# Two re-ordered hand-overs in a fused macaron block: the second normalisation, and the second half of the last FFN

## Chip, cores and metric

One Trainium2 chip, 8 cores. Each core runs the same program on its own sequence (256 tokens of width 128, fp32) and exchanges nothing with the others. The metric is the device time in microseconds of the slowest core; before the change it was 55.63 (median of 3 runs, 55.56 to 55.83).

## The reference

```python
x = x + 0.5 * ffn(layernorm(x))      # expand 128 -> 512, butterfly, gelu, butterfly, contract 512 -> 128
x = x + attention(layernorm(x))      # 16 heads of 8, causal, softmax, the heads summed through WO
x = x + 0.5 * ffn(layernorm(x))      # the same weights again
```

`x` is (8, 256, 128). The layernorm has no gain or bias. Both butterflies are linear, so the kernel folds them into the two FFN weight matrices once, at its start, and then every FFN is two dense products with a gelu between.

## The kernel before

The 256 tokens of a core are two halves of 128 (`u` = 0, 1). Every stage is written out by hand for each engine, and the order on an engine is the order in which its block of code issues; semaphores join the engines. There is no scheduler.

**Around the second normalisation** (the one ahead of attention) each half goes through the same hand-overs. VectorE adds the FFN's result to the residual (`residual`, line 721), takes its moments (`stats`, lines 608 and 614); GpSimd takes the power -1/2 (`rstd_half`, line 369); VectorE writes the normalised half (`normalise`, line 618). TensorE transposes it (`transposed_x`, line 865), ScalarE copies it from PSUM into `XNT` (`copy_xnt`, line 444), and TensorE multiplies it by the weights: `keys(n)` (line 951) and `queries(n)` (line 955) give heads 0 to 7 of half n, `keys_second(u)` (line 959) the keys of heads 8 to 15, and `values(u)` (line 962) the values. ScalarE writes a rounded key tile `KS` with the bias (`high_k`, line 507); VectorE writes the remainder into its lower 64 partitions (`low_k`, line 734: partitions 64 to 127); the same pair for the queries is `high_q` and `low_q` (lines 512 and 741). Copies of `KS` masked by head go to `KM`, one per head; they are shared out among VectorE (line 750), ScalarE (line 520), GpSimd (line 420) and, for heads 12 to 15, DMAs.

**Attention** runs in 13 steps, each of up to four heads: `scores(i)` on TensorE (line 1000 puts the mask into PSUM, line 1003 adds the scores), `maxima(i)` on VectorE (line 762), `exps(i)` on ScalarE (line 540), `transposed_p(i)` on TensorE (line 1024), a copy of it, and the product with the values (line 1042). On TensorE `scores(0)` stands behind everything of the second half. On VectorE `maxima(0)` stands behind the second half's `low_k`, `low_q` and masks. Both orders matter below.

**The second FFN** works per half: four `up` matmuls (line 910), four gelus (line 492), and four `down` matmuls (line 919) summed in one bank; then the residual (line 721) and a DMA of that half to the output. CHUNKS sets in what order the four chunks go. The second half's transpose stands between the first half's second and third `down`, and ScalarE copies it from PSUM behind the first half's four gelus.

`warm(n)` issues n matmuls of ones against ones (128x512, bf16) whose result nothing reads; they keep TensorE busy in its waits. `WARM_LN` holds how many stand at each place.

An fp32 matmul appears in the trace as two weight loads and two passes, so `up` and `down` rows count two for each call.

Of the kernel before, what the change touches and what calls it, by code (L numbers as in the profile page):

```python
# [13 lines left out]
S, D, H = 256, 128, 16  # L14
DH = D // H
HID = 4 * D
C = HID // D
# [12 lines left out]
for n, (u, g) in enumerate(UNITS):  # L30
# [1 line left out]
    STEPS += [(n, range(a, b)) for a, b in zip(cuts, cuts[1:])]  # L32

BOTH = (0, 1)
MASKS = {"vector": [(0, (0,)), (1, (0,)), (0, (1,)), (1, (1,))],
         "scalar": [(2, (0,)), (3, (0,)), (2, (1,)), (3, (1,))],
         "gpsimd": [(h, (half,)) for half in range(2) for h in (4, 5, 6, 7)] + [(h, BOTH) for h in (8, 9, 10, 11)]}
BY_DMA = range(12, 16)
DMAS = 2 * len(BY_DMA)

# [16 lines left out]
FOLD_AFTER = 5  # L57
OT_ON_VECTOR = LAST - 2
WARMUP = 11
WARM_LN = (5, 1, 2)  # L60
WARM_END = (1, 2)
DIAGONALS = [(half, c, a) for half in range(2) for c in range(2) for a in range(2)]
CHUNKS = [2 * a + c for c in range(2) for a in range(2)]
# [57 lines left out]
def build(nc, x, tables, w_exp, w_con, w_qk, w_v, w_o, cols, rows, out):  # L121
    ctx = ExitStack()
    with ctx:
# [3 lines left out]
        def sem(name):  # L127
            return ctx.enter_context(nc.semaphore(name))
# [92 lines left out]
        xn_act = sem("xn_act")  # L221
        xnt_done = sem("xnt_done")
        xnt_ready = sem("xnt_ready")
        inside_ready = sem("inside_ready")
        e_up_ready = sem("e_up_ready")
        e_both_ready = sem("e_both_ready")
# [207 lines left out]
        def _(act):  # L434
# [7 lines left out]
            def copy_xnt(n, u, sign=1.0):  # L442
                act.wait_ge(xnt_done, U * n + u + 1)
                act.activation(XNT[:, u * 128:(u + 1) * 128], XNT_BANK[n][u][:, 0:128], ACT.Copy, scale=sign).then_inc(xnt_ready, 1)
# [64 lines left out]
            def high_q(n):  # L509
                a, at = KQ_OF[n]  # L510
                act.wait_ge(qkv_done, Q_DONE[n])
                act.activation(QP[:, a, 0, at], Q_AT[n], ACT.Identity, bias=BQS[:, a:a + 1]).then_inc(q_high, 1)

            def masked_k(wanted):

                at = slice(wanted[0] * 128, (wanted[-1] + 1) * 128)
                act.wait_ge(k_low, wanted[-1] + 1)
                for h, halves in MASKS["scalar"]:
                    if halves == wanted:
                        act.activation(KM[:, h, at], KS[:, 0, at], ACT.Copy, scale=HM[:, h:h + 1]).then_inc(km_act, 1)  # L520
# [2 lines left out]
            act.wait_ge(biases_ready, 1)  # L523
            high_k(0)
            high_q(0)
            copy_xnt(1, 1)
            masked_k((0,))
            high_k(1)
            high_q(1)
            masked_k((1,))  # L530
# [52 lines left out]
            copy_xnt(2, 0, -1.0)  # L583
            for k in range(C):
                gelu(1, 0, k)
            copy_xnt(2, 1)
            for k in range(C):
                gelu(1, 1, k)

# [1 line left out]
        def _(dve):  # L591
# [6 lines left out]
            def stats(n, halves):  # L598

                for u in halves:  # L600
                    moments(n, u)
                for u in halves:
                    aggregate(n, u)
# [12 lines left out]
            def normalise(n, u):  # L616
                dve.wait_ge(rs_ready, U * n + u + 1)
                dve.tensor_scalar(XN[:, u, :], X[n][:, u, :], MV[:, u, 0:1], RS[:, u:u + 1],
                                  ALU.subtract, ALU.mult).then_inc(xn_ready, 1)
# [97 lines left out]
            def residual(n, u, ps, done, dst, ready):  # L717

                dve.wait_ge(xb_ready, U * n + u + 1)
                dve.wait_ge(*done)  # L720
                dve.tensor_tensor(dst[:, u, :], XB[n][:, u, :], ps[:, 0:D], ALU.add).then_inc(ready, 1)

            for u in range(U):
                residual(0, u, FFN_DOWN[0][u], (down_done, u + 1), X[1], x_ready)
                stats(1, [u])
            for u in range(U):
                normalise(1, u)

            def low_k(n):

                a, at = KQ_OF[n]
                low = slice(HALF_ROWS, D)
                dve.wait_ge(k_high, n + 1)
                dve.scalar_tensor_tensor(KS[low, a, at], K_AT[n][low, :], COL[low, COL_BK + a:COL_BK + a + 1],  # L734
                                         KS[low, a, at].bitcast(F32), ALU.add, ALU.subtract).then_inc(k_low, 1)

            def low_q(n):

                a, at = KQ_OF[n]
                dve.wait_ge(q_high, n + 1)  # L740
                dve.scalar_tensor_tensor(QP[:, a, 1, at], Q_AT[n], BQS[:, a:a + 1], QP[:, a, 0, at].bitcast(F32),
                                         ALU.add, ALU.subtract).then_inc(q_low, 1)

            def masked_k(wanted):

                at = slice(wanted[0] * 128, (wanted[-1] + 1) * 128)
                dve.wait_ge(k_low, wanted[-1] + 1)
                for h, halves in MASKS["vector"]:
                    if halves == wanted:
                        dve.tensor_scalar(KM[:, h, at], KS[:, h // HPS, at], HM[:, h % HPS:h % HPS + 1], None, ALU.mult).then_inc(km_dve, 1)  # L750

            dve.wait_ge(biases_ready, 1)
            for n in range(U):
                low_k(n)
                low_q(n)
                masked_k((n,))

            def maxima(i):

# [39 lines left out]
            for i in range(len(STEPS) + 1):  # L799
                if i < len(STEPS) - 1:  # L800
                    maxima(i)
                if i == 0:
                    dve.wait_ge(qkv_done, V_DONE)
                    dve.tensor_tensor(VS[:, :, :, 0:DH], V_AT.rearrange("p (u h d) -> p u h d", u=U, d=DH),
                                      ROW[:, ROW_BV, :].rearrange("p (h d) -> p h d", d=DH).unsqueeze(1).to_broadcast([128, U, H, DH]),
                                      ALU.add).then_inc(v_ready, 1)
                    low_k(2)
                n = unit_ends(i - FOLD_AFTER)
                if n == 4:

                    copy_p(i - 2)
                    zh(n)
                elif n is not None:
                    zh(n, lambda: copy_p(i - 2))
                elif i == len(STEPS):
                    copy_ot(OT_ON_VECTOR)
                    copy_p(i - 2)
                elif i >= 2:
                    copy_p(i - 2)
                if i == 2:  # L820
                    low_q(2)
                if i == len(STEPS) - 2:
                    maxima(i + 1)
# [19 lines left out]
            moments(2, 1)  # L843
            aggregate(2, 1)
            normalise(2, 1)
            residual(2, 0, FFN_DOWN[1][0], (down_done, U + 1), Y, y_ready)
            residual(2, 1, FFN_DOWN[1][1], (down_done, U + 2), Y, y_ready)

        @block.tensor
        def _(pe):  # L850
            def warm(n, bank=P[2]):

                for _ in range(n):
                    pe.matmul(bank[:, :], ONES[:, 0:128], ONES, start=True, stop=True)  # L854
# [3 lines left out]
            def transposed_x(n, u):  # L858
                if n < 2:
                    pe.wait_ge(xn_ready, U * n + u + 1)  # L860
                elif u == 0:
                    pe.wait_ge(xn_act, 1)
                else:
                    pe.wait_ge(xn_ready, U * n + 1)
                pe.transpose(XNT_BANK[n][u][:, 0:128], XN[:, u, :], IDF[:, :]).then_inc(xnt_done, 1)
# [91 lines left out]
            def keys_second(u):  # L957
                at = slice(u * 128, (u + 1) * 128)
                return pe.matmul(K_AT[2][:, at], WQK[:, 2 * STACKS - 1, :], XNT[:, at], start=True, stop=True)

            def values(u):
                return pe.matmul(V_AT[:, u * D:(u + 1) * D], XNT[:, u * 128:(u + 1) * 128], WV[:, :], start=True, stop=True)
# [7 lines left out]
            pe.wait_ge(xnt_ready, U + 1)  # L970
            keys(0).then_inc(qkv_done, 1)
            queries(0).then_inc(qkv_done, 1)
            transposed_x(1, 1)
            keys_second(0)
            values(0)
            warm(WARM_LN[2])
            pe.wait_ge(xnt_ready, U + 2)
            keys(1).then_inc(qkv_done, 1)
            queries(1).then_inc(qkv_done, 1)
            keys_second(1).then_inc(qkv_done, 1)  # L980
            values(1).then_inc(qkv_done, 1)

            def scores(i):

# [100 lines left out]
            for i in range(len(STEPS)):  # L1085
                scores(i)
                if i == 0:
                    queries(2).then_inc(qkv_done, 1)
                if i >= 2:
                    transposed_p(i - 2)  # L1090
                if unit_ends(i - FOLD_AFTER) is not None:
                    transposed_o(unit_ends(i - FOLD_AFTER))
                if unit_ends(i - PV_AFTER) is not None:
                    pv(unit_ends(i - PV_AFTER))
# [21 lines left out]
            pe.wait_ge(xnt_ready, 2 * U + 1)  # L1116
            for k in range(C):
                up(1, 0, k)
            for k in range(C // 2):
                down(1, 0, k)  # L1120
            transposed_x(2, 1)
            for k in range(C // 2, C):
                down(1, 0, k)
            pe.wait_ge(xnt_ready, 2 * U + 2)
            for k in range(C):
                up(1, 1, k)
            for k in range(C):
                down(1, 1, k)

# [78 lines left out]
```

## Time and profile before

| | |
|---|---|
| median of 3 runs | 55.63 us |
| the profiled execution: its own time | 55.70 us |
| its span (first to last instruction, slowest core) | 54.1 us |
| spans of the 8 cores | 53.3 to 54.1 us |
| mean granted TensorE clock | 1.000 on six cores, 0.995 and 0.998 on two |
| busy share, TensorE matmul / VectorE / ScalarE / GpSimd | 89% / 62% / 69% / 46% |

The span is what the trace holds; the own time is 1.6 us longer, for what lies outside it. All sums below are made in microseconds from the span's start of core 1. The kernel takes its first normalised half into attention at about 18.8 us, does attention from about 22.5 to 46 us, and the second FFN from 47.1 us to the end. The busy share is high everywhere, but a busy TensorE includes the `warm` matmuls, so the waits have to be read from the order of events.

### The profile page before, as it was taken

To read this page: it belongs to the slowest core of one execution; us is meant where nothing else is said; L and a number is where in the kernel's file an instruction comes from. 1 tells how busy PE (TensorE), PEld (TensorE's weight loads), DVE (VectorE), ACT (ScalarE), POOL (GpSimd) and SP (SyncE) were. 2 spreads that over 40 slices of the span, in tenths; PEclk is the share of its full clock that TensorE was granted. 3 is DMA by queue.
4 is the path that set the end of the run, shared out by engine and by line. 5 is a ranking of instruction groups with operands and counts; after the bars stand their busy time and mean duration, and the time that the engine had idled before them with its cause. 6 is when DMAs were issued, how large, how long until landed. Compare 5 with 4: busy or idle time off the path is not lost.

```text
span 54.1 us, 1452 instructions; the slowest of 8 cores (53.3 to 54.1 us)
## 1 busy us (share of the span) xinstructions
PE 48.4 (89%) x351; PEld 34.5 (64%) x351; DVE 33.5 (62%) x108; ACT 37.2 (69%) x109; POOL 25.1 (46%) x56
## 2 busy tenths in 40 slices
PE   1999997998998959987999999999999999799920
PEld 1333886897897237952666768767785665498910
DVE  0519936939804634799987963994999676522020
ACT  0828569898459626779989769888777877273800
POOL 3797199099795140999999740000000007150000
PEclk9999999999999999999999999999999999999999
DMA  0399977000000000000000000000000000000101
GB/s 0 79 243 177 277 179 211 2 0 6 0 12 12 0 0 0 0 0 0 6 12 12 12 6 12 0 0 0 0 0 12 6 0 0 0 0 6 48 0 48
DMA packets 1720, 1.87 MB, mean 34 GB/s; under 512 B 368, under 2 KB 1200, under 8 KB 1712
## 3 DMA queue, kind: packets, MB, share of 16 engines
q1 hardware_dynamic: 1568, 1.76, 13.3%
q8 instruction: 3, 0.05, 0.4%
q10 hardware_dynamic: 144, 0.02, 0.2%
q14 instruction: 5, 0.04, 0.2%
HBM read 1.58 MB, written 0.13 MB: 32 GB/s over the span
## 4 chain that ended last, share of the span: by engine, by line
PE 69%; DVE 9%; ACT 8%; issue 7%; POOL 1%; DVEq 0%; ACTq 0%; POOLq 0%
PE P L1024 11%; PE P L854 10%; PE P L1003 8%; PE P L919 8%; PE P L1042 7%; PE P L910 5%; PE P L1000 4%; PE P L898 3%; PE P L872 3%; PE P L929 3%; PE P L880 2%; ACT PX L540 2%; PE P L1071 2%; DVE DN L672 2%; ACT KS L507 1%
## 5 line engine op out<-in xcount | busy, mean ns | idle before, releaser
L540 ACT ACTIVATE PX<-P,NM 128x128 f32<-128x128 f32 (+1 forms) x32 | 11.3, 421 | 1.6 <-DVE NM L762 1.2
L762 DVE TENSOR_REDUCE NM<-P 128x2 f32<-128x512 f32 (+2 forms) x13 | 8.3, 646 | 2.8 <-PE P L1003 2.6
L369 POOL TENSOR_TENSOR RS<-MV,HALF 128x1 f32<-128x1 f32 x4 | 2.2, 558 | 16.2 <-DVE MV L614 16.2
L420 POOL TENSOR_SCALAR KM<-KS,HM 128x128 fp32r<-128x128 f32 (+1 forms) x12 | 8.4, 718 | 2.1 <-DVE KS L734 2.1
L1003 PE MATMUL P<-KM,QP 128*128 128x512 f32 (+1 forms) x26 | 9.1, 434 | 0.0
L854 PE MATMUL P<-const-bfloat16-1.0 128*128 128x512 bf16 x22 | 8.1, 505 | 1.1 <-PEq L1168 1.1
L1024 PE MATMUL P<-IDF,PX 128*128 128x128 f32 x48 | 7.5, 275 | 0.4 <-ACT PX L540 0.4
L1024 PEld LDWEIGHTS P<-IDF,PX 128*128 128x128 f32 x48 | 5.6, 140 | 2.6 <-issue 1.7
L492 ACT ACTIVATE HT<-P,BUP 128x128 f32<-128x128 f32 x16 | 4.7, 366 | 2.1 <-PE P L910 2.1
L770 DVE COPY PT<-P 128x512 f32<-128x512 f32 (+1 forms) x9 | 5.6, 617 | 0.0
L854 PEld LDWEIGHTS P<-const-bfloat16-1.0 128*128 128x128 bf16 x22 | 2.6, 124 | 3.9 <-issue 3.5
L919 PE MATMUL P<-WDN,HT 128*128 128x128 f32 x32 | 4.9, 287 | 0.2 <-ACT HT L492 0.2
L910 PE MATMUL P<-XNT,WUP 128*128 128x128 f32 x32 | 4.5, 280 | 0.1
L919 PEld LDWEIGHTS P<-WDN,HT 128*128 128x128 f32 x32 | 4.2, 190 | 0.5 <-issue 0.3
L910 PEld LDWEIGHTS P<-XNT,WUP 128*128 128x128 f32 x32 | 4.0, 191 | 0.8 <-issue 0.8
L1003 PEld LDWEIGHTS P<-KM,QP 128*128 128x128 f32 x26 | 4.3, 193 | 0.1
L1042 PE MATMUL P<-PT,VS 128*32 128x128 f32 x88 | 4.3, 281 | 0.0
L1000 PE MATMUL P<-MSK,IDB 128*128 128x256 bf16 (+2 forms) x13 | 3.9, 303 | 0.1
L449 ACT ACTIVATE DIAG<-IDF,COL 128x128 f32<-128x128 f32 x8 | 2.5, 390 | 1.2 <-DMA COL<-cols 1.2
L548 ACT ACTIVATE PT<-P 128x512 f32<-128x512 f32 x4 | 2.4, 597 | 1.1 <-PE P L1024 1.0
L399 POOL TENSOR_SCALAR PARTD<-DN,COL 128x128 f32<-128x128 f32 x4 | 2.4, 616 | 1.3 <-DVE DN L672 1.3
L1042 PEld LDWEIGHTS P<-PT,VS 128*32 128x32 f32 x88 | 2.1, 108 | 1.3 <-issue 1.3
(115 smaller groups left out, 88.4 us busy)
## 6 DMA issues: line engine op xcount, KB each, us to landing
WEXP<-w_exp SPq DMA_DIRECT2D x1, 258.0 KB, 3.9
WCON<-w_con SPq DMA_DIRECT2D x1, 256.0 KB, 5.0
WQK<-w_qk SPq DMA_DIRECT2D x1, 256.0 KB, 5.7
ROW<-rows SPq DMA_DIRECT2D x1, 256.0 KB, 5.7
TAB<-tables SPq DMA_DIRECT2D x1, 176.0 KB, 2.9
X<-x SPq DMA_DIRECT2D x1, 128.0 KB, 4.1
WO<-w_o SPq DMA_DIRECT2D x1, 128.0 KB, 5.6
KM<-KS SPq DMA_DIRECT2D x8, 8.0 KB
```

Of the source, the lines that this page charges most:

```text
L420: pool.tensor_scalar(KM[:, h, at], KS[:, h // HPS, at], HM[:, h % HPS:h % HPS + 1], None, ALU.mult).then_inc(km_pool, 1)
L492: act.activation(HT[:, c, u * 128:(u + 1) * 128], FFN_UP[n][k][:, 0:128], ACT.Gelu, bias=BUP[:, c:c + 1])\
L540: ins = act.activation(PX[:, i % 2, n * keys:(n + 1) * keys], S_BANK[i % 3][:, n * keys:(n + 1) * keys], ACT.Exp, bias=NM[:, i % 3, n:n + ...
L762: dve.tensor_reduce(NM[:, i % 3, 0:n], S_BANK[i % 3][:, 0:width(i)].rearrange("p (n k) -> p n k", n=n), AX.X, ALU.max, negate=True).then_i ...
L770: dve.tensor_copy(PT[:, i % PT_BUFS, 0:width(i) // 128, :], PT_BANK[i % 2][:, 0:width(i)].rearrange("p (n q) -> p n q", q=128)).then_inc(p ...
L854: pe.matmul(bank[:, :], ONES[:, 0:128], ONES, start=True, stop=True)
L910: pe.matmul(FFN_UP[n][k][:, 0:128], WUP[:, c * 128:(c + 1) * 128], XNT[:, u * 128:(u + 1) * 128], start=True, stop=True).then_inc(up_done, 1)
L919: ins = pe.matmul(FFN_DOWN[n][u][:, 0:D], HT[:, c, u * 128:(u + 1) * 128], WDN[:, c, :], start=k == 0, stop=k == C - 1)
L1000: pe.matmul(by_tile[:, 1::2, :] if u else by_tile, IDB[:, :], MSK[:, 0:len(heads), :], start=True, stop=False, skip_group_check=True)
L1003: ins = pe.matmul(ps[:, 0:width(i)], QP[:, a, part, u * 128:(u + 1) * 128], KM[:, HPG * g + heads.start:HPG * g + heads.stop, 0:(u + 1) * ...
L1024: ins = pe.transpose(PT_BANK[i % 2][:, n * 128:(n + 1) * 128], PX[:, i % 2, n * 128:(n + 1) * 128], IDF[:, :])
L1042: ins = pe.matmul(OT_BANK[n % 3][quadrant(r), 0:128], VS[:, keys, HPG * g + r, :], PT[:, i % PT_BUFS, (r - heads.start) * (u + 1) + keys, ...
```

## The change

On VectorE the first half's `normalise` moves ahead of the second half's residual and moments, and the second half's `normalise` moves behind the first half's `low_k`. TensorE transposes the second half only after the first half's keys, queries, second keys and values, and the second half's `keys_second` and `values` move behind `scores(0)`. ScalarE copies the second half's `XNT` behind its two masks of the first half. One mask (head 1, first half) goes from VectorE to the front of GpSimd's list. The warm matmuls of this stage are 2, 1, 3, 2 where they were 5, 1, 2. Of the second FFN, the second half's transpose stands behind the first `down` instead of the second, VectorE copies it instead of ScalarE, and the first half's last `down` moves between the third and the fourth `up` of the second half.

```diff
-MASKS = {"vector": [(0, (0,)), (1, (0,)), (0, (1,)), (1, (1,))],
+MASKS = {"vector": [(0, (0,)), (0, (1,)), (1, (1,))],
-         "gpsimd": [(h, (half,)) for half in range(2) for h in (4, 5, 6, 7)] + [(h, BOTH) for h in (8, 9, 10, 11)]}
+         "gpsimd": [(1, (0,))] + [(h, (half,)) for half in range(2) for h in (4, 5, 6, 7)] + [(h, BOTH) for h in (8, 9, 10, 11)]}
-WARM_LN = (5, 1, 2)
+WARM_LN = (2, 1, 3, 2)
 # ScalarE
             high_k(0)
             high_q(0)
+            masked_k((0,))
             copy_xnt(1, 1)
-            masked_k((0,))
...
             for k in range(C):
                 gelu(1, 0, k)
-            copy_xnt(2, 1)
 # VectorE
-            for u in range(U):
-                residual(0, u, FFN_DOWN[0][u], (down_done, u + 1), X[1], x_ready)
-                stats(1, [u])
-            for u in range(U):
-                normalise(1, u)
+            residual(0, 0, FFN_DOWN[0][0], (down_done, 1), X[1], x_ready)
+            stats(1, [0])
+            normalise(1, 0)
+            residual(0, 1, FFN_DOWN[0][1], (down_done, 2), X[1], x_ready)
+            stats(1, [1])
...
-            for n in range(U):
-                low_k(n)
-                low_q(n)
-                masked_k((n,))
+            low_k(0)
+            normalise(1, 1)
+            low_q(0)
+            masked_k((0,))
+            low_k(1)
+            low_q(1)
+            masked_k((1,))
...
             normalise(2, 1)
+            dve.wait_ge(xnt_done, U * 2 + 2)
+            dve.tensor_copy(XNT[:, 128:S], XNT_BANK[2][1][:, 0:128]).then_inc(xnt_dve, 1)
             residual(2, 0, FFN_DOWN[1][0], (down_done, U + 1), Y, y_ready)
 # TensorE
             queries(0).then_inc(qkv_done, 1)
-            transposed_x(1, 1)
             keys_second(0)
+            pe.wait_ge(x_ready, U)
             values(0)
             warm(WARM_LN[2])
+            transposed_x(1, 1)
+            warm(WARM_LN[3])
             pe.wait_ge(xnt_ready, U + 2)
             keys(1).then_inc(qkv_done, 1)
             queries(1).then_inc(qkv_done, 1)
-            keys_second(1).then_inc(qkv_done, 1)
-            values(1).then_inc(qkv_done, 1)
...
                 scores(i)
                 if i == 0:
+                    keys_second(1).then_inc(qkv_done, 1)
+                    values(1).then_inc(qkv_done, 1)
                     queries(2).then_inc(qkv_done, 1)
...
-            for k in range(C // 2):
-                down(1, 0, k)
+            down(1, 0, 0)
             transposed_x(2, 1)
-            for k in range(C // 2, C):
-                down(1, 0, k)
-            pe.wait_ge(xnt_ready, 2 * U + 2)
-            for k in range(C):
-                up(1, 1, k)
+            down(1, 0, 1)
+            down(1, 0, 2)
+            pe.wait_ge(xnt_dve, 1)
+            up(1, 1, 0)
+            up(1, 1, 1)
+            up(1, 1, 2)
+            down(1, 0, 3)
+            up(1, 1, 3)
```

VectorE, from the first FFN's second residual to the first maxima, before (XN is the normalised half, KS and QP the remainders of `low_k` and `low_q`, KM a mask, NM the maxima):

```order
L721 TENSOR_TENSOR X<-XB,P 128x128
L608 BN_STATS ST<-X 128x6
L614 BN_AGGR MV<-ST 128x2
L618 TENSOR_SCALAR XN<-X,MV,RS 128x128 x2
L734 SCALAR_TENSOR_TENSOR KS<-P,COL,KS 64x128
L741 SCALAR_TENSOR_TENSOR QP<-P,BQS,QP 128x128
L750 TENSOR_SCALAR KM<-KS,HM 128x128 x2
L734 SCALAR_TENSOR_TENSOR KS<-P,COL,KS 64x128
L741 SCALAR_TENSOR_TENSOR QP<-P,BQS,QP 128x128
L750 TENSOR_SCALAR KM<-KS,HM 128x128 x2
L762 TENSOR_REDUCE NM<-P 128x4
```

and the same stretch of VectorE in the changed kernel:

```order
L618 TENSOR_SCALAR XN<-X,MV,RS 128x128
L721 TENSOR_TENSOR X<-XB,P 128x128
L608 BN_STATS ST<-X 128x6
L614 BN_AGGR MV<-ST 128x2
L734 SCALAR_TENSOR_TENSOR KS<-P,COL,KS 64x128
L618 TENSOR_SCALAR XN<-X,MV,RS 128x128
L741 SCALAR_TENSOR_TENSOR QP<-P,BQS,QP 128x128
L750 TENSOR_SCALAR KM<-KS,HM 128x128
L734 SCALAR_TENSOR_TENSOR KS<-P,COL,KS 64x128
L741 SCALAR_TENSOR_TENSOR QP<-P,BQS,QP 128x128
L750 TENSOR_SCALAR KM<-KS,HM 128x128 x2
L765 TENSOR_REDUCE NM<-P 128x4
```

The first XN stands three rows sooner; the second stands behind the first KS remainder, which itself comes out of the first half's keys. The maxima still stand behind all of the second half.

TensorE, from the first half's transpose to the first scores, before (MSK,IDB is `scores`' mask; the row of ones is `warm`):

```order
L865 MATMUL P<-IDF,XN 128x128
L854 MATMUL P<-const-bfloat16-1.0 128x512
L951 MATMUL P<-XNT,WQK 128x128
L955 MATMUL P<-XNT,WQS 128x128
L865 MATMUL P<-IDF,XN 128x128
L959 MATMUL P<-XNT,WQK 128x128
L962 MATMUL P<-WV,XNT 128x128
L854 MATMUL P<-const-bfloat16-1.0 128x512 x2
L951 MATMUL P<-XNT,WQK 128x128
L955 MATMUL P<-XNT,WQS 128x128
L959 MATMUL P<-XNT,WQK 128x128
L962 MATMUL P<-WV,XNT 128x128
```

and in the changed kernel, up to the second keys that now follow `scores(0)`:

```order
L965 MATMUL P<-XNT,WQK 128x128
L968 MATMUL P<-WV,XNT 128x128
L860 MATMUL P<-const-bfloat16-1.0 128x512 x3
L871 MATMUL P<-IDF,XN 128x128
L860 MATMUL P<-const-bfloat16-1.0 128x512 x2
L957 MATMUL P<-XNT,WQK 128x128
L961 MATMUL P<-XNT,WQS 128x128
L1006 MATMUL P<-MSK,IDB 128x512
L1009 MATMUL P<-KM,QP 128x512 x2
L965 MATMUL P<-XNT,WQK 128x128
```

The second transpose stands behind the first half's values and three warm matmuls, and the first scores stand directly behind the second half's queries.

TensorE, the second FFN, before (XNT,WUP is `up`, WDN,HT is `down`):

```order
L910 MATMUL P<-XNT,WUP 128x128 x4
L919 MATMUL P<-WDN,HT 128x128 x2
L865 MATMUL P<-IDF,XN 128x128
L919 MATMUL P<-WDN,HT 128x128 x2
L910 MATMUL P<-XNT,WUP 128x128 x4
L919 MATMUL P<-WDN,HT 128x128 x4
```

and changed:

```order
L916 MATMUL P<-XNT,WUP 128x128 x4
L925 MATMUL P<-WDN,HT 128x128
L871 MATMUL P<-IDF,XN 128x128
L925 MATMUL P<-WDN,HT 128x128 x2
L916 MATMUL P<-XNT,WUP 128x128 x3
L925 MATMUL P<-WDN,HT 128x128
L916 MATMUL P<-XNT,WUP 128x128
L925 MATMUL P<-WDN,HT 128x128 x4
```

The transpose is one `down` sooner, and one `down` of the first half lies between the second half's third and fourth `up`.

## Rows read from the trace of the kernel before

**Rows 1.** The page, part 4: the chain that ended last, by engine.

```profile
PE 69%; DVE 9%; ACT 8%; issue 7%; POOL 1%; DVEq 0%; ACTq 0%; POOLq 0%
```

**Rows 2.** One stretch: length; PE, PEld, DVE, ACT, POOL busy us; granted clock; DMA.

```profile
30.00:44.00 14.00, 14.00 (x154) 10.12 (x152) 10.90 (x36) 11.39 (x33) 1.41 (x4) 1.00 0.02 5
```

**Rows 3.** Timeline, second normalisation: start us, us, engine, line, operation [idle before].

```profile
17.25 0.57 POOL L369 TENSOR_TENSOR RS<-MV,HALF 128x1 f32<-128x1 f32 x1 [0.55 <-DVE MV L614]
...
17.85 0.29 DVE L721 TENSOR_TENSOR X<-XB,P 128x128 f32<-128x128 f32 x1 [0.75 <-PE P L919]
...
18.75 0.34 DVE L618 TENSOR_SCALAR XN<-X,MV,RS 128x128 f32<-128x128 f32 x1
18.98 0.55 POOL L369 TENSOR_TENSOR RS<-MV,HALF 128x1 f32<-128x1 f32 x1 [1.16 <-DVE MV L614]
...
19.23 0.30 PE L865 MATMUL P<-IDF,XN 128*128 128x128 f32 x1 [0.40 <-DVE XN L618]
...
19.63 0.28 ACT L444 ACTIVATE XNT<-P 128x128 f32<-128x128 f32 x1 [1.17 <-PE P L865]
19.63 0.34 DVE L618 TENSOR_SCALAR XN<-X,MV,RS 128x128 f32<-128x128 f32 x1 [0.54 <-POOL RS L369]
...
20.05 0.46 PE L951 MATMUL P<-XNT,WQK 128*128 128x128 f32 x2 [0.30 <-ACT XNT L444]
...
20.61 0.37 ACT L507 ACTIVATE KS<-P,COL 128x128 fp32r<-128x128 f32 x1 [0.70 <-PE P L951]
...
21.08 0.36 DVE L734 SCALAR_TENSOR_TENSOR KS<-P,COL,KS 64x128 fp32r<-64x128 f32 x1 [1.10 <-ACT KS L507]
...
...
21.12 0.60 PE L854 MATMUL P<-const-bfloat16-1.0 128*128 128x512 bf16 x2
...
21.53 0.69 ACT L520 ACTIVATE KM<-KS,HM 128x128 fp32r<-128x128 f32 x2
...
21.56 0.44 PE L951 MATMUL P<-XNT,WQK 128*128 128x128 f32 x2
```

**Rows 4.** Timeline, from the second half's keys to attention's first transpose.

```profile
22.13 0.35 ACT L507 ACTIVATE KS<-P,COL 128x128 fp32r<-128x128 f32 x1
...
22.57 0.81 PE L1003 MATMUL P<-KM,QP 128*128 128x512 f32 x2
22.58 0.36 DVE L734 SCALAR_TENSOR_TENSOR KS<-P,COL,KS 64x128 fp32r<-64x128 f32 x1 [0.28 <-ACT KS L507]
22.97 0.35 DVE L741 SCALAR_TENSOR_TENSOR QP<-P,BQS,QP 128x128 fp32r<-128x128 f32 x1
...
23.23 0.47 DVE L750 TENSOR_SCALAR KM<-KS,HM 128x128 fp32r<-128x128 f32 x2
23.62 0.69 DVE L762 TENSOR_REDUCE NM<-P 128x4 f32<-128x512 f32 x1
...
24.40 1.14 ACT L540 ACTIVATE PX<-P,NM 128x128 f32<-128x128 f32 x4 [0.32 <-DVE NM L762]
...
25.68 0.63 PE L1024 MATMUL P<-IDF,PX 128*128 128x128 f32 x4 [0.39 <-ACT PX L540]
```

**Rows 5.** Timeline, the second FFN, and ahead of it one VectorE copy from PSUM.

```profile
42.38 0.29 DVE L826 COPY ZT<-P 128x128 f32<-128x128 f32 x1 [0.40 <-PE P L1075]
...
47.79 0.40 DVE L618 TENSOR_SCALAR XN<-X,MV,RS 128x128 f32<-128x128 f32 x1 [0.80 <-POOL RS L369]
...
48.16 0.72 PE L919 MATMUL P<-WDN,HT 128*128 128x128 f32 x4
...
49.08 0.28 ACT L444 ACTIVATE XNT<-P 128x128 f32<-128x128 f32 x1 [0.22 <-PE P L865]
...
49.50 1.13 PE L910 MATMUL P<-XNT,WUP 128*128 128x128 f32 x8
...
50.05 1.14 ACT L492 ACTIVATE HT<-P,BUP 128x128 f32<-128x128 f32 x4 [0.70 <-PE P L910]
```

**Rows 6.** The page, part 5: the gelus, count, busy us, mean ns of one.

```profile
L492 ACT ACTIVATE HT<-P,BUP 128x128 f32<-128x128 f32 x16 | 4.7, 366 | 2.1 <-PE P L910 2.1
```

More of the change, by code:

```diff
@@ L223, in build @@
         xnt_ready = sem("xnt_ready")
+        xnt_dve = sem("xnt_dve")
         inside_ready = sem("inside_ready")
@@ L803, in _ @@
                     dve.wait_ge(qkv_done, V_DONE)
+                    dve.wait_ge(vs_zero, 1)
                     dve.tensor_tensor(VS[:, :, :, 0:DH], V_AT.rearrange("p (u h d) -> p u h d", u=U, d=DH),
```

## The prediction, made before the changed kernel ran

> **What bounds the kernel now.** I read the chain that ended last first: TensorE holds 69% of it, VectorE and ScalarE under a tenth each [rows 1]. Then the busy time by stretch: from 30 to 44 us TensorE is busy for all 14.00 us at a granted clock of 1.00 [rows 2]. The timeline shows that it enters this saturated stretch at 25.68, when the first step's exponentials are done, 0.39 us behind its own previous work [rows 4]. So attention is a block that moves as a whole: whatever delays its first exponentials delays the end by as much, and work moved within TensorE gains nothing inside it. The change acts on the entry to this block, and on the tail behind it.
>
> At the entry, follow the hand-overs of one half [rows 3]. XN starts at 18.75, its transpose at 19.23 (+0.48), the copy at 19.63 (+0.40), the keys at 20.05 (+0.42), KS on ScalarE at 20.61 (+0.56), the remainder on VectorE at 21.08 (+0.47). That is 1.30 us from XN to keys and 2.33 us from XN to the remainder, with 0.10 to 0.14 us from one engine's end to the next one's start. The second half's XN starts at 19.63 and its keys at 21.56, 1.93 us later, since it queues behind the first half; its remainder starts at 22.58. From there VectorE doesn't wait: the query remainder at 22.97, two masks at 23.23, the maxima at 23.62, although the scores have ended at 23.38; then the exponentials at 24.40 and attention's first transpose at 25.68 [rows 4]. So the entry is set by the **second** half, by way of VectorE's queue: from the second half's key remainder, 22.58, to 23.62 is 1.04 us, and to 25.68 is 3.10 us.
>
> **Part one, the second normalisation.** The first half's XN stood behind the second half's residual and moments. GpSimd's result for it ends at 17.25 + 0.57 = 17.82, and with the 0.10 us of the next such hand-over (18.98 + 0.55 = 19.53, XN at 19.63) XN can start at 17.92 instead of 18.75: **0.83 us sooner** [rows 3]. TensorE and ScalarE follow: transpose 18.40, copy 18.80, keys 19.22, KS 19.78, key remainder 20.25.
>
> The second half pays. Its residual starts at 18.18 instead of 17.85, behind XN: I give XN 0.26 us of VectorE, which is what a query remainder of like length takes before the mask behind it starts (22.97 to 23.23) [rows 3, 4]. Its GpSimd result then ends at 19.53 + 0.33 = 19.86. But its XN stands behind the first half's key remainder, at 20.25. The instruction behind a key remainder starts 0.39 us after it, although that lasts 0.36 (22.58 to 22.97) [rows 4]. So XN starts at 20.25 + 0.39 = 20.64 where it had 19.63. Nothing queues ahead of it any more: TensorE has issued the first half's four products (from 19.22, eight passes, 0.9 us by the pace of eight in 1.13 with the last one's own length [rows 5]) and three warm matmuls (0.9 us at most, by 0.60 for two) by 21.0, before the transpose at 21.12, and ScalarE has copied the masks, from about 20.71 (20.25 + 0.36 + 0.10) to 21.40 (0.69 for the pair), before the transposed half is there at 20.64 + 0.48 + 0.40 = 21.52 [rows 3]. Hence keys at 20.64 + 1.30 = 21.94 (was 21.56) and key remainder at 20.64 + 2.33 = 22.97 (was 22.58): **+0.39 us**.
>
> The Trainium skill, page "VectorE: DVE Perf Modes", section "Two Vector instructions with no wait between them", says that a Vector instruction whose input or output begins in another quadrant of partitions than its predecessor's is held until all earlier ones have finished. The key remainder writes partitions 64 to 127 and XN writes from 0, so by the rule XN would be held; the trace agrees at the query remainder, 0.39 us where the key remainder lasts 0.36, against 0.26 where nothing changes quadrant. Without the hold XN would start 0.13 us sooner.
>
> What is taken from the second half's path doesn't reach the end. `scores(0)` loses `keys_second` and `values` ahead of it; TensorE starts it at about 21.94 + 0.50 = 22.44 and it ends near 23.3 instead of 23.38, but the maxima wait in VectorE's queue. By the 1.04 us above they start at 22.97 + 1.04 = 24.01. The mask given to GpSimd shortens VectorE's first group, 1 us before anyone needs the engine. The two products that are now behind `scores(0)` take about 0.45 us (four passes, at 0.11 each as in the eight of 1.13 us [rows 5]) and end before the second step's masks do, at about 24.1. GpSimd starts its masks 0.83 us sooner and has one more, so it too is done no later. Part one costs **+0.39**. Bounds: +0.26 if XN can follow the key remainder after 0.26 us, as the mask follows the query remainder, +0.50 if ScalarE's two masks, which by this working end only 0.12 us ahead of the copy, slip by 0.23. I take +0.39, since the only instruction seen behind a key remainder gives it.
>
> **Part two, the second FFN.** XN of the second half ends at 47.79 + 0.40 = 48.19 and could be transposed at 48.33; it is behind two `down` calls, whose four passes begin at 48.16. The copy on ScalarE starts at 49.08, ends at 49.36, and `up` starts at 49.50 [rows 5]. With one `down` ahead the transpose starts when its two passes are through, at about 48.45 (the first pass behind a wait takes longer). It ends 0.27 later, VectorE starts its copy at 48.82, and the copy takes 0.29, by the nearest row, a VectorE copy of the same 128x128 from PSUM [rows 5]; ScalarE's takes 0.28. It ends at 49.11 and `up` starts at 49.25: **0.25 us sooner**. Bounds: 0.15 if the transpose's weight load can't overlap the `down`, 0.30 if it starts at 48.38.
>
> Some of it is lost again. The end is set by the last of four gelus, which must have the fourth `up`. Now the gelus start at 50.05 and take 1.14 in all, so with 0.37 for one [rows 6] the last starts at 50.82. The eight `up` passes end at 50.63, so the fourth result could be taken at 50.73: 0.09 us of slack. The `down` put in front of the fourth `up` takes two passes, 0.22 us. So the last gelu starts 0.25 - (0.22 - 0.09) = **0.12 us** sooner, and the end with it. The first half's residual and output DMA come some 0.8 us later, but more than 1 us before the second's. Bounds for this part: 0 to -0.20.
>
> **Sum.** 55.70 + 0.39 - 0.12 = 55.97 against the profiled execution's own 55.70, that is +0.27, or +0.49%. This execution is 0.07 above the median of the runs shown, so against the median 55.63 it is 55.90. What a measurement of this kernel can tell from no change is about 0.5%, 0.28 us, and the forecast lies right on this line. For the likeliest case the bounds give +0.06 (0.26 - 0.20) to +0.50 (0.50 - 0), 55.7 to 56.1.
>
> **The rivals.**
> *The first half sets the entry.* Were the maxima to start when `scores(0)` is done, 0.10 us behind about 23.3, the entry would be 23.4 instead of 23.62, and with part two the kernel -0.22 - 0.12 = -0.34, 55.3. For it speaks that the first half is 0.83 us sooner; against it that VectorE has the second half's remainders and masks in front of the maxima. It decides from the point where the second half's key remainder starts before 22.36, which takes XN at 20.03, ahead of the first half's key remainder. Chance 0.10.
> *Attention absorbs the delay.* If one of its later steps waits for something that is not delayed (GpSimd's masks, say), part one is hidden and -0.12 is left: 55.5. Against it, TensorE has no idle time in 30 to 44 us [rows 2]. Chance 0.13.
> *The tail gives nothing.* The transpose misses its place or the copy on VectorE is slower than the row, and the `down` in between costs its whole 0.22: then +0.39 or up to +0.50 is left, 56.0 to 56.15. Chance 0.13.
> *The clock.* TensorE has longer waits around the first transpose, with three warm matmuls fewer ahead of it. If the granted clock fell from 1.00 to the lower of its two levels, 1.2 GHz, the transpose (0.30) and the keys (0.46) on the chain would take twice as long [rows 3], and scores after them too: about +0.8 at the least, 56.7. Against it: the clock stays at 1.00 through waits of like length now, and eight warm matmuls remain in this stage. Chance 0.04.
> My forecast has 0.60.
>
> **The numbers.** Time 55.9. The forecast's case splits about evenly at +0.28. Slower by over 0.5%: 0.28 of the forecast, 0.11 of the tail, 0.04 of the clock, 0.43. Within 0.5%: 0.32, 0.10 of the absorbed case, 0.02 of the tail, 0.44. Faster: 0.10 and 0.03, 0.13. The range 55.45 to 56.15 leaves out the first and the last rival and little else.
>
> **What the new profile should show.** XN of the first half at 17.9 and its key remainder at 20.25 (relative to this core's times; the cores differ by up to 0.8 us in their start, so differences count); the second XN 0.39 behind the first key remainder; second keys at 21.9; maxima at 24.0, behind two masks and not behind `scores(0)`; first attention transpose at 26.1; then the same distance to the second FFN as now. In the tail, 1.06 us from XN's end to the first `up` instead of 1.31, and 0.13 us more from that `up` to the end. I am wrong if the maxima wait for the scores, if XN starts earlier behind the key remainder, or if the stretch from attention's first transpose to the second FFN changes its length.

## The result, and the profile after

The changed kernel takes 56.09 us (median of 14 runs, 55.92 to 57.6) beside 55.81 for the kernel before in the same sessions (55.56 to 56.22): a ratio of **1.0052**, 95% interval 1.0030 to 1.0074. The sum of the prediction was +0.27 us, or +0.49%. Its time, 55.9 us, was built on a kernel before of 55.63; in these sessions that kernel took 55.81, and these 0.18 us are nearly all of the 0.19 by which the measured time lies above the forecast. Medians here are over all executions; ratios leave out those in which one die ran longer at a lower clock, and those over 1.5% above the kernel's fastest, such as the one of 57.6.

In the page of the changed kernel, the shares of the chain that ended last are those of [rows 1] but for a point or two:

```profile
PE 70%; DVE 9%; issue 7%; ACT 6%; POOL 2%; DVEq 1%; ACTq 0%; POOLq 0%
```

Its busy time by stretch (PE, PEld, DVE, ACT, POOL, clock, DMA), with TensorE as full as in [rows 2]:

```profile
30.00:44.00 14.00, 14.00 (x153) 10.17 (x152) 11.06 (x34) 11.39 (x33) 1.40 (x3) 1.00 0.02 5
```

The shares don't show the change; the timeline does. This is the second normalisation in the changed kernel, on core 2, which answers to [rows 3, 4] on core 1. GpSimd's result for the first half starts at 17.34 here and at 17.25 there, so 0.09 us is taken off each time before it is compared.

```profile
17.34 0.57 POOL L370 TENSOR_TENSOR RS<-MV,HALF 128x1 f32<-128x1 f32 x1 [0.55 <-DVE MV L614]
...
18.01 0.34 DVE L618 TENSOR_SCALAR XN<-X,MV,RS 128x128 f32<-128x128 f32 x1 [0.82 <-POOL RS L370]
18.27 0.28 DVE L721 TENSOR_TENSOR X<-XB,P 128x128 f32<-128x128 f32 x1
...
19.39 0.55 POOL L370 TENSOR_TENSOR RS<-MV,HALF 128x1 f32<-128x1 f32 x1 [1.49 <-DVE MV L614]
...
20.35 0.36 DVE L734 SCALAR_TENSOR_TENSOR KS<-P,COL,KS 64x128 fp32r<-64x128 f32 x1 [1.10 <-ACT KS L508]
20.74 0.34 DVE L618 TENSOR_SCALAR XN<-X,MV,RS 128x128 f32<-128x128 f32 x1
...
21.11 0.35 DVE L741 SCALAR_TENSOR_TENSOR QP<-P,BQS,QP 128x128 fp32r<-128x128 f32 x1
...
21.63 0.28 ACT L445 ACTIVATE XNT<-P 128x128 f32<-128x128 f32 x1
...
22.05 0.46 PE L957 MATMUL P<-XNT,WQK 128*128 128x128 f32 x2
...
22.62 0.81 PE L1009 MATMUL P<-KM,QP 128*128 128x512 f32 x2
...
23.07 0.36 DVE L734 SCALAR_TENSOR_TENSOR KS<-P,COL,KS 64x128 fp32r<-64x128 f32 x1 [1.41 <-ACT KS L508]
...
24.12 0.68 DVE L765 TENSOR_REDUCE NM<-P 128x4 f32<-128x512 f32 x1
...
26.18 0.63 PE L1030 MATMUL P<-IDF,PX 128*128 128x128 f32 x4 [0.39 <-ACT PX L541]
```

GpSimd's second result is there at 19.39 + 0.55 = 19.94, but the second XN stands in VectorE's queue until 20.74, 0.39 us behind the key remainder it was put behind. From there it goes straight through: keys at 22.05, second key remainder at 23.07, maxima at 24.12, attention's first transpose at 26.18. Less 0.09 that is 26.09, against 25.68 before. VectorE now waits 1.41 us ahead of the second key remainder where it waited 0.28 [rows 4].

The second FFN of the changed kernel, which answers to [rows 5]:

```profile
48.29 0.40 DVE L618 TENSOR_SCALAR XN<-X,MV,RS 128x128 f32<-128x128 f32 x1 [0.80 <-POOL RS L370]
48.66 0.46 PE L925 MATMUL P<-WDN,HT 128*128 128x128 f32 x2
48.96 0.27 PE L871 MATMUL P<-IDF,XN 128*128 128x128 f32 x1
...
49.34 0.29 DVE L851 COPY XNT<-P 128x128 f32<-128x128 f32 x1 [0.65 <-PE P L871]
49.77 0.91 PE L916 MATMUL P<-XNT,WUP 128*128 128x128 f32 x6
50.33 1.26 ACT L493 ACTIVATE HT<-P,BUP 128x128 f32<-128x128 f32 x4 [0.97 <-PE P L916]
50.52 0.39 PE L925 MATMUL P<-WDN,HT 128*128 128x128 f32 x2
50.74 0.39 PE L916 MATMUL P<-XNT,WUP 128*128 128x128 f32 x2
...
52.30 0.29 DVE L721 TENSOR_TENSOR Y<-XB,P 128x128 f32<-128x128 f32 x1 [1.00 <-PE P L925]
```

From XN's end (48.69) to the first `up` it is 1.08 us instead of 1.31. The four gelus take 1.26 us instead of 1.14: the fourth has to wait for the `up` that stands behind a `down`.

The whole kernel can be read in three distances, and all experiments below are read in them. The **entry** is from the start of GpSimd's result for the first half to attention's first transpose. The **block** is from there to the second FFN's first `up`. The **tail** is from that `up` to the start of the last residual. Worked out for every core of each profile, in us; each number stands for its cores within 0.02:

| kernel | entry | block | tail |
|---|---|---|---|
| before | 8.44 to 8.45 | 21.40 | 4.82 |
| changed | 8.85 on five cores, 8.97 on three | 21.40 | 4.71 |
| part one alone | 8.85 on six, 8.97 on two | 21.41 | 4.82 |
| part two alone | 8.45 on seven, 8.56 on one | 21.40 | 4.71 |
| XN ahead | 8.16 | 21.41 | 4.71 |
| down in the gap | 8.45 on six, 8.56 on two | 21.41 | 4.59 |
| both ahead (two runs) | 8.04 | 21.41 | 4.59 |
| XN later | 9.15 | 21.40 | 4.71 |
| products only | 8.45 on four, 8.56 on four | 21.41 | 4.82 |
| no warm matmuls | 8.85 on two, 8.97 on four, 9.54 and 9.59 | 21.40, on the last two 21.54 | 4.71 |
| GpSimd waits | 7.91 | 21.73 | 4.59 |

### The profile page after: what moved, and what is told of

It reads as the page before. It is cut to its first block, busy times and chain, and to the rows that moved or that the text cites. A ratio compares the mean times of both kernels' runs of the same rounds, so it can differ in the third digit from the quotient of the medians.

```text
span 54.5 us, 1456 instructions; the slowest of 8 cores (53.8 to 54.5 us)
## 1 busy us (share of the span) xinstructions
PE 48.5 (89%) x351; PEld 34.1 (63%) x351; DVE 33.4 (61%) x108; ACT 37.2 (68%) x108; POOL 25.6 (47%) x57
## 4 chain that ended last, share of the span: by engine, by line
PE 70%; DVE 9%; issue 7%; ACT 6%; POOL 2%; DVEq 1%; ACTq 0%; POOLq 0%
PE P L860 12%; PE P L1030 11%; PE P L1009 8%; PE P L1048 7%; PE P L925 6%; PE P L916 5%; PE P L1006 4%; PE P L904 3%; PE P L878 3%; PE P L935 3%; POOL RS L370 2%; PE P L871 2%; ACT PX L541 2%; PE P L1077 2%; PE P L957 2%
## 5 line engine op out<-in xcount | busy, mean ns | idle before, releaser
L421 POOL TENSOR_SCALAR KM<-KS,HM 128x128 fp32r<-128x128 f32 (+1 forms) x13 | 9.1, 714 | 0.9 <-DVE KS L734 0.9
```

The source lines that it names most:

```text
L421: pool.tensor_scalar(KM[:, h, at], KS[:, h // HPS, at], HM[:, h % HPS:h % HPS + 1], None, ALU.mult).then_inc(km_pool, 1)
```

## The experiments

**1. Part one alone.** The changed kernel with the second FFN of before.

```diff
-            down(1, 0, 0)
-            transposed_x(2, 1)
-            down(1, 0, 1)
...
+            for k in range(C // 2):
+                down(1, 0, k)
+            transposed_x(2, 1)
...
-            dve.tensor_copy(XNT[:, 128:S], XNT_BANK[2][1][:, 0:128]).then_inc(xnt_dve, 1)
+            copy_xnt(2, 1)
```

> The change's first part alone (second normalisation and attention's entry); the second FFN is as before. My account: the entry costs the whole 0.39 us and nothing is given back, so about +0.4 us against before, ratio 1.007, and the stretch from attention's first transpose to the end as long as before. The rival that attention absorbs the delay: ratio 1.000. The rival that the first half sets the entry: below 1.000.

Measured: 56.24 us, ratio 1.0075 (1.0048 to 1.0102), entry 8.85 and tail 4.82. Part one costs its 0.4 us whole, and the block keeps its length, so attention absorbs none of it.

**2. Part two alone.** The kernel before with the new second FFN.

> The change's second part alone (second FFN); all ahead of it as before. My account: the second half's up starts 0.25 us sooner, the last gelu 0.12 us sooner, so about -0.12 us, ratio 0.998. The rival that the tail gives nothing: 1.000 or up to 1.002, with the second half's last gelu no sooner relative to XN than before.

Measured: 55.66 us, ratio 0.9977 (0.9952 to 1.0002). The interval reaches just to 1, but the trace is plain: the tail is 4.71 on all eight cores, 0.11 shorter.

**3. XN ahead.** The changed kernel with the second half's XN ahead of the first key remainder, and nothing queued in front of its transpose and copy.

```diff
             stats(1, [1])
+            normalise(1, 1)
...
             low_k(0)
-            normalise(1, 1)
             low_q(0)
...
             high_q(0)
+            copy_xnt(1, 1)
             masked_k((0,))
-            copy_xnt(1, 1)
-WARM_LN = (2, 1, 3, 2)
+WARM_LN = (2, 1, 1, 2)
```

> The changed kernel with one thing undone: VectorE writes the second half's XN as soon as GpSimd's result is there, ahead of the first half's key remainder; ScalarE copies the transposed second half ahead of its two masks, and one warm matmul instead of three stands ahead of the transpose, so that nothing queues in front of it. If the place of XN behind the key remainder is the cost, XN starts 0.68 us sooner than in the changed kernel, the second half's key remainder 0.68 us sooner (22.29 instead of 22.97 by the times of core 1), and the entry to attention 0.29 us sooner than before: with the second part's -0.12 about -0.41 us against before, ratio 0.993. If the first half or the products moved behind the first scores are what costs, it stays at 1.005.

Measured: 55.47 us, ratio 0.9952 (0.9921 to 0.9982). VectorE in this kernel, with GpSimd's first result starting at 17.62 (core 6), so that 0.37 comes off for core 1 of before:

```profile
20.33 0.35 DVE L618 TENSOR_SCALAR XN<-X,MV,RS 128x128 f32<-128x128 f32 x1 [0.80 <-POOL RS L370]
...
20.71 0.36 DVE L735 SCALAR_TENSOR_TENSOR KS<-P,COL,KS 64x128 fp32r<-64x128 f32 x1
...
22.67 0.36 DVE L735 SCALAR_TENSOR_TENSOR KS<-P,COL,KS 64x128 fp32r<-64x128 f32 x1 [0.98 <-ACT KS L508]
...
23.72 0.68 DVE L765 TENSOR_REDUCE NM<-P 128x4 f32<-128x512 f32 x1
```

XN at 19.96 and the second key remainder at 22.30, as worked out (19.96 and 22.29). The entry is 0.28 us shorter than before although the first half's key remainder is 0.08 later than in the changed kernel. The place of one VectorE instruction, with the copy and the transpose free to follow it, turns +0.41 into -0.28. The ratio expected was 0.993, inside the interval.

**4. Down in the gap.** Part two alone, with the first half's last `down` in TensorE's wait for the copy.

```diff
             transposed_x(2, 1)
-            down(1, 0, 1)
-            down(1, 0, 2)
+            for k in range(1, C):
+                down(1, 0, k)
             pe.wait_ge(xnt_dve, 1)
-            up(1, 1, 0)
-            up(1, 1, 1)
-            up(1, 1, 2)
-            down(1, 0, 3)
-            up(1, 1, 3)
+            for k in range(C):
+                up(1, 1, k)
```

> The second part alone, but with the first half's last down ahead of the second half's first up, in TensorE's wait for VectorE's copy, instead of ahead of the fourth up. If that down costs what I worked out, 0.13 us is kept: the last gelu 0.25 us sooner than before, ratio 0.9955, and 0.13 us under the run with the second part alone. If the wait has no room for it, or the gelus and not the fourth up set the end, both runs are equal.

Measured: 55.72 us, ratio 0.9984 (0.9954 to 1.0014). By the times alone this is unclear, and not told apart from experiment 2. The trace tells them apart: the tail is 4.59 on all eight cores, 0.23 shorter than before (the 0.25 expected less 0.02) and 0.12 shorter than in experiment 2, and the gelus of the second half take 1.14 us again (core 4):

```profile
48.70 0.90 PE L921 MATMUL P<-WDN,HT 128*128 128x128 f32 x6
48.97 0.29 DVE L847 COPY XNT<-P 128x128 f32<-128x128 f32 x1 [0.65 <-PE P L867]
49.44 1.10 PE L912 MATMUL P<-XNT,WUP 128*128 128x128 f32 x8
...
49.97 1.14 ACT L493 ACTIVATE HT<-P,BUP 128x128 f32<-128x128 f32 x4 [0.97 <-PE P L912]
```

**5. XN later.** The changed kernel with `low_q(0)` ahead of `normalise(1, 1)`.

```diff
             low_k(0)
-            normalise(1, 1)
             low_q(0)
+            normalise(1, 1)
```

> The changed kernel with the second half's XN one place further back on VectorE, behind the first half's query remainder. Nothing else moves. If XN's place is what sets the entry, it costs one for one: XN starts 0.65 us behind the key remainder (0.39 + 0.26) instead of 0.39, so the entry is 0.26 us later than in the changed kernel, +0.53 us against before, ratio 1.0095. If anything else sets it (the masks, the products, the copy), the time stays at 1.005.

Measured: 56.33 us, ratio 1.0088 (1.0060 to 1.0117). XN starts 0.27 us later against GpSimd's first result (3.67 instead of 3.40), the second key remainder 0.26, the entry 0.30 against five cores of the changed kernel. It is one for one, with 0.04 more in the masks, of which below.

**6. Products only.** The kernel before with `keys_second(1)` and `values(1)` behind `scores(0)`.

```diff
             queries(1).then_inc(qkv_done, 1)
-            keys_second(1).then_inc(qkv_done, 1)
-            values(1).then_inc(qkv_done, 1)
...
                 if i == 0:
+                    keys_second(1).then_inc(qkv_done, 1)
+                    values(1).then_inc(qkv_done, 1)
                     queries(2).then_inc(qkv_done, 1)
```

> The kernel before with one part of the change: the second half's second keys and values behind the first scores on TensorE. My account: the first scores start up to 0.1 us sooner, but VectorE's queue holds the maxima, so nothing moves: ratio 1.000, maxima still 1.04 us behind the second key remainder. If the first scores set the entry it is up to 0.1 us faster; if the products then delay the second step, slower.

Measured: 55.87 us, ratio 0.9999 (0.9970 to 1.0028). The second key remainder stands where it stood on every core. But on four cores the maxima start 1.16 us behind it, not 1.04, and the entry is 0.12 longer there; so my "still 1.04" holds on half of them. The moved products need not be the cause: in experiments 2 and 4, whose second normalisation is that of the kernel before, one and two cores show the same 1.16.

**7. No warm matmuls.** The changed kernel with `WARM_LN = (0, 0, 0, 0)`.

> The changed kernel without any of the eight warm matmuls of this stage (the ones at the start and in the second FFN stay). They are on no other engine's path, so if the granted clock stays at 1.00 the entry is where it is in the changed kernel, ratio 1.005. If the waits let the clock fall to the lower level, the matmuls behind them take twice as long and the kernel is 1 us or more slower, ratio 1.02 or above.

Measured: 56.68 us, ratio 1.0128 (1.0089 to 1.0168); by the medians, 56.68 against 55.80, it is 1.016. It is the clock case, though less than its 1.02, since the fall came on some cores of an execution only. In each of the ten executions two to five cores show a mean clock of 0.969 or less; in two of them (58.08 and 57.97 us) two cores show 0.94. In the profiled one cores 6 and 7 have a mean clock of 0.969 and an entry of 9.54 and 9.59; the other six enter like the changed kernel. TensorE on core 7 by stretch (busy, clock, DMA), and its second keys and first scores:

```profile
20.00:22.00 2.00, 1.19 (x5) 0.79 0.00 0
22.00:24.00 2.00, 2.00 (x9) 0.50 0.00 0
24.00:26.00 2.00, 2.00 (x11) 0.85 0.00 0
```

```profile
21.11 0.71 PE L957 MATMUL P<-XNT,WQK 128*128 128x128 f32 x2 [0.52 <-ACT XNT L445]
...
22.12 1.41 PE L1009 MATMUL P<-KM,QP 128*128 128x512 f32 x2
```

From 22 to 24 us the granted clock is 0.50, the 1.2 GHz level; the keys take 0.71 us instead of 0.46, the scores 1.41 instead of 0.81.

**8. Both ahead.** Built on experiments 3 and 4: the second half's residual ahead of the first half's XN too, and the second transpose ahead of `values(0)`.

```diff
-            normalise(1, 0)
             residual(0, 1, FFN_DOWN[0][1], (down_done, 2), X[1], x_ready)
+            normalise(1, 0)
             stats(1, [1])
             normalise(1, 1)
...
             keys_second(0)
+            transposed_x(1, 1)
             pe.wait_ge(x_ready, U)
             values(0)
             warm(WARM_LN[2])
-            transposed_x(1, 1)
-            warm(WARM_LN[3])
...
-WARM_LN = (2, 1, 1, 2)
+WARM_LN = (2, 1, 2)
```

> A version that follows from the account: VectorE does the second half's residual first, then the first half's XN, then the second half's moments and its XN, all ahead of the first key remainder; TensorE transposes the second half ahead of the first half's values; ScalarE copies it ahead of its masks; the second FFN as in the run with the last down in the gap. By my working the second half's XN starts at 19.76 instead of 20.64 in the changed kernel (times of core 1), its key remainder at 22.09, so the entry to attention lies 0.49 us ahead of the kernel before, and the tail gives 0.25: -0.7 us, ratio 0.987. If the first half set the entry, which is 0.2 us later here than in the changed kernel, the entry would be worse than in the run with XN ahead.

Measured: 55.05 us, ratio 0.9861 (0.9824 to 0.9897). It was run a second time beside experiment 9:

> The version with both halves ahead once more, beside the one in which GpSimd waits: ratio 0.986 again, mask pair 0.66 us.

55.19 us, ratio 0.9883 (0.9842 to 0.9925). The second key remainder starts 4.79 us behind GpSimd's first result against 5.34 before, 0.55 sooner, where 0.49 was expected. But the entry gained only 0.40. What is missing is in VectorE's masks (core 5):

```profile
22.26 1.18 POOL L421 TENSOR_SCALAR KM<-KS,HM 128x128 fp32r<-128x128 f32 x2
...
22.87 0.41 DVE L751 TENSOR_SCALAR KM<-KS,HM 128x128 fp32r<-128x128 f32 x1
```

The first mask takes 0.41 us here and the pair 0.66 (0.65 on some cores), where the pair takes 0.47 in [rows 4]. In the changed kernel three cores have a pair of 0.58, the other five 0.47. Here are its core 4, and then its core 5:

```profile
22.94 0.58 DVE L750 TENSOR_SCALAR KM<-KS,HM 128x128 fp32r<-128x128 f32 x2
...
23.07 0.62 POOL L421 TENSOR_SCALAR KM<-KS,HM 128x128 fp32r<-128x128 f32 x1
```

```profile
23.61 0.47 DVE L750 TENSOR_SCALAR KM<-KS,HM 128x128 fp32r<-128x128 f32 x2
...
23.74 0.73 POOL L421 TENSOR_SCALAR KM<-KS,HM 128x128 fp32r<-128x128 f32 x1
```

GpSimd works on its own masks in both, and its mask starts 0.13 us behind VectorE's pair in both. On core 4 the pair is the longer one, on core 5 GpSimd's mask is. So one of the two engines loses about 0.11 us either way, and only where VectorE loses it does the entry grow.

**9. GpSimd waits.** "Both ahead", with GpSimd held back while VectorE does that pair, and the mask of head 1 back on VectorE, in the group ahead of it.

```diff
-            for h, halves in MASKS["gpsimd"]:
+            for k, (h, halves) in enumerate(MASKS["gpsimd"]):
+                if k == 2:
+                    pool.wait_ge(km_dve, len(MASKS["vector"]))
                 masked_k(h, halves)
-         "gpsimd": [(1, (0,))] + [(h, (half,)) for half in range(2) for h in (4, 5, 6, 7)] + [(h, BOTH) for h in (8, 9, 10, 11)]}
+         "gpsimd": [(h, (half,)) for half in range(2) for h in (4, 5, 6, 7)] + [(h, BOTH) for h in (8, 9, 10, 11)]}
```

> The version with both halves ahead, and GpSimd kept still while VectorE copies its second pair of masks: GpSimd does two masks and then waits until VectorE's masks are done; the mask of head 1 is back on VectorE. In the traces so far this pair takes 0.47 us on some cores and 0.58 or 0.66 on others, with the same instructions ahead. If GpSimd's masks at the same time are the cause, the pair takes 0.47 us on all eight cores, the maxima start 1.04 us behind the second key remainder instead of 1.20, and the entry is 0.16 us sooner: 0.003 under the ratio of the same version without the wait, about 0.983. If the cause is something else in VectorE's own order, the pair stays at 0.66. If GpSimd's own masks then come late for attention's steps, the stretch from attention's first transpose to the second FFN grows beyond 21.41 us.

Measured: 55.37 us, ratio 0.9916 (0.9887 to 0.9945). The pair takes 0.47 or 0.48 us on all eight cores, the maxima start 1.04 or 1.05 behind the key remainder, the entry is 0.14 shorter, as expected. ScalarE's masks run beside the pair as they did, so they are not the cause. But the block is 21.73 instead of 21.41, which costs more than the entry gains, and the ratio isn't the 0.983 of the expectation. Its trace, core 5 for the masks and core 7 (the profile's own) for the block:

```profile
21.73 0.47 DVE L753 TENSOR_SCALAR KM<-KS,HM 128x128 fp32r<-128x128 f32 x2
22.12 0.68 DVE L767 TENSOR_REDUCE NM<-P 128x4 f32<-128x512 f32 x1
22.43 0.60 POOL L421 TENSOR_SCALAR KM<-KS,HM 128x128 fp32r<-128x128 f32 x1 [1.29 <-DVE KM L753]
```

```profile
30.35 0.38 PE L1007 MATMUL P<-MSK,IDB 128*128 128x512 bf16 x1 [0.26 <-POOL KM L421]
```

GpSimd rests for 1.29 us, finishes its masks of heads 8 to 11 at about 30.2, and the scores that need them wait for it inside the block. Its last mask ends 5.35 us behind attention's first transpose, where it was 4.48 in experiment 8, 0.87 us later.

## Why the prediction was right, and where it was off

**The entry.** That attention moves as a block and its entry is set by the second half through VectorE's queue is shown: the block is 21.38 to 21.42 us on every core of before, after and seven of the experiments, and moving XN by +0.27 or -0.69 us moved the entry by +0.30 and -0.69 (experiments 5 and 3). The first half is 0.83 us sooner, as worked out, and worth nothing.

**The term +0.39.** XN at 20.65, second keys at 21.96, second key remainder at 22.98, less the 0.09 us between the cores; the sum had 20.64, 21.94, 22.97. The entry cost 0.41. The 0.39 us behind a key remainder was the right price for XN too, and the hold doubled as a check: the query remainder behind XN, which reads PSUM from partition 0 where the key remainder read it from 64, also starts late, 0.37 us behind XN. In experiment 5 XN stands behind the query remainder, which begins at partition 0 like XN, and starts 0.27 us behind it. The Trainium skill, "VectorE: DVE Perf Modes", section "Two Vector instructions with no wait between them", says that an instruction whose input or output begins in another quadrant (32 partitions) than its predecessor's is held until the earlier ones have finished. The trace agrees: 0.39 and 0.37 us are longer than the instruction ahead (0.36 and 0.34), 0.27 is shorter than it (0.35).

**The term -0.12.** The tail is 0.11 shorter. The transpose started at 48.87 by core 1's times less 0.42 for the later entry and block, which is the 48.45 of the sum; `up` came 1.08 behind XN, not 1.06. The 0.13 lost to the `down` in front of the fourth `up` is shown by experiment 4: 0.12.

**The mis-sized term.** The 1.04 us from the second key remainder to the maxima was taken as fixed. It is not: on three of eight cores of the changed kernel it is 1.16, because the mask pair takes 0.58 instead of 0.47. The profile before had 0.47 on all eight, but a hint stood in it: the first half's pair, beside GpSimd's masks too, took 0.56 on the same core 1.

```profile
21.61 0.61 POOL L420 TENSOR_SCALAR KM<-KS,HM 128x128 fp32r<-128x128 f32 x1 [2.08 <-DVE KS L734]
...
21.73 0.56 DVE L750 TENSOR_SCALAR KM<-KS,HM 128x128 fp32r<-128x128 f32 x2
```

Experiment 9 shows that GpSimd's masks at the same time are the cause. It puts the entry's cost at 0.41 on five cores and 0.53 on three, the latter past my bound of +0.50. It is no cost of the change alone: experiments 2, 4 and 6, which keep VectorE's and GpSimd's order of before, have it on one, two and four cores, so the kernel before may have it in other executions than the profiled one. As the slowest core gives the time, this may be part of the measured +0.52%, but the interval of 0.30% to 0.74% is too wide to say.

**Rivals.** "The first half sets the entry" fell: the maxima start 0.69 us behind the end of the first scores (22.62 + 0.81 to 24.12). "Attention absorbs the delay" fell: the block didn't change. Experiment 9 shows what it takes for GpSimd's masks to matter there: with the last one 0.87 us later behind attention's first transpose the block grew by 0.32. "The tail gives nothing" fell. "The clock" didn't come about with the eight warm matmuls of the changed kernel, and did without them; in that form I had given it +0.8 us at the least, and the two cores paid 0.69 and 0.74 at the entry (against 8.85) and 0.14 in the block.

## What to carry to other kernels

Where two halves share a queue, the half that comes last sets the next stage. Sending the first one ahead is only free if nothing of the last one queues behind an instruction that waits for the first one's results; here one such place cost 0.4 us against the kernel before, and without it the entry was 0.3 us shorter than before. Fill a wait with work that is ready during it (the `down` in the gap), not with work put in front of the one result that the next engine waits for. And where a stage ends in a saturated block, measure changes by three distances, entry, block and tail, for every core: they repeat to 0.02 us, but for the 0.12 of the mask pair, where the times of one kernel spread from 55.56 to 56.22.

## What the runs showed of the hardware

**VectorE and GpSimd side by side.** A pair of 128x128 fp32 masks on VectorE, SBUF to SBUF, takes from 0.47 to 0.66 us while GpSimd does masks of its own; with GpSimd still it takes 0.47. Over the second half's pair on all cores of all profiles the two engines' times go together. Where the pair takes 0.47 or 0.48 beside GpSimd, one of GpSimd's masks takes 0.70 to 0.75 us instead of its 0.60. Where the pair takes 0.51 to 0.66, none of GpSimd's takes over 0.63. So one of the two always pays, 0.11 us or so in most cases and up to 0.19. With starts that agree to 0.01 us it is the one engine on some cores and the other on others; what decides it stays open. The Trainium skill, "GPSIMD Engine Reference", section "1. Specifications", says that GpSimd shares its SBUF interfaces with VectorE, with contention where a VectorE instruction has two SBUF inputs or runs in a 2-port perf mode. The trace agrees that masks of the two engines cost each other time, the 0.11 to 0.19 us above; in which mode VectorE's mask runs, no run here shows.

**TensorE's clock.** With eight warm matmuls in this stage the granted clock is 1.00 in the profiles of before and after up to the last residuals. Without them TensorE waits four times in this stage, 0.67, 0.52, 0.78 and 0.52 us, each time between matmuls. On core 6 it is busy for 1.13 us from 18 to 20 us and for 1.15 from 20 to 22, and the clock falls to 0.50; core 7 does the same. The other six cores have the same waits, core 3 with 1.06 and 0.70 us of busy time in these stretches, and keep 1.00. So the waits alone don't tell which core falls, and what does stays open. The Trainium skill, "TensorE: Matmul & The Clock Gate", section "Part 1: The HAM clock gate (the "warmup" mystery)", gives these two levels, 1.2 and 2.4 GHz, and ties them to how busy the engine has been; the trace agrees on the two levels, 0.50 and 1.00. One execution of experiment 6, which has the warm matmuls of the kernel before, took 58.38 us with a mean clock of 0.97 on one core; no trace shows where the clock fell in it. The matmuls that compute nothing are worth about 0.8 us on a core that would fall, 0.69 or 0.74 at the entry and 0.14 in the block.
